# A two-layer graph attention kernel: edge chunks in pairs instead of one by one, each pair's gathers in a row

**Profile.** The page is one execution under the profiler, slowest core; times in us unless marked ns, Lnnn a source line. Parts: engine busy times, 40 slices in busy tenths (PEclk is TensorE's granted clock), DMA queues, the critical chain, the costliest instruction groups (busy, mean ns, idle before and its releaser), DMA issues. The chain is left out here.

```text
span 4268.7 us, 63382 instructions
## 1 busy us (share of the span) xinstructions
PE 2755.5 (65%) x9790; PEld 1923.7 (45%) x9790; DVE 3523.7 (83%) x12390; ACT 2244.4 (53%) x7167; POOL 3085.1 (72%) x3189
## 2 busy tenths in 40 slices
PE   6566666666666666666655666666665656566665
PEld 5444444444444444444433444444443434344444
DVE  5588888888888888888857888888888888888887
ACT  4445555555555555555544555555554545555545
POOL 3277777777777777777747777777777777777774
PEclk9877777777777777777777777777777777777777
DMA  7455555555555555555535555555555555555553
GB/s 220 153 146 150 149 149 149 150 150 150 149 150 150 148 150 150 149 150 150 149 98 150 161 165 164 165 165 166 162 164 165 164 164 164 165 165 164 166 162 104
DMA packets 342190, 661.78 MB, mean 155 GB/s; under 512 B 99106, under 2 KB 211530, under 8 KB 341914
## 3 DMA queue, kind: packets, MB, share of 16 engines
q0 software_dynamic: 151056, 429.17, 36.8%
q1 hardware_dynamic: 128952, 172.16, 13.2%
q10 hardware_dynamic: 62018, 59.05, 4.0%
HBM read 597.44 MB, written 62.65 MB: 155 GB/s over the span
## 5 line engine op out<-in xcount | busy, mean ns | idle before, releaser
L510 POOL DMA_INDIRECT rows_all<-table,edge x3136 | 3044.1, 971 | 1128.5 <-issue 1123.9
L1158 PE MATMUL bank<-rows_all,onehot 128*128 128x264 f32 x6272 | 1931.2, 469 | 22.6 <-DVE rows_all L880 5.5
L1158 PEld LDWEIGHTS bank<-rows_all,onehot 128*128 128x128 f32 x6272 | 1438.6, 236 | 482.8 <-issue 183.1
L581 ACT ACTIVATE rows_all<-rows_all 128x64 f32<-128x64 f32 x3584 | 878.2, 336 | 3.7
L1139 PE MATMUL bank<-ident,ahead 128*4 128x128 f32 x224 | 72.9, 326 | 995.8 <-DVE behind L896 963.9
L880 DVE TENSOR_TENSOR rows_all<-rows_all,bank 128x768 f32<-128x768 f32 (+1 forms) x672 | 658.5, 1035 | 0.0
L1168 PE MATMUL bank<-total,heir 128*128 128x264 f32 x448 | 272.2, 711 | 404.4 <-DVE total L1005 386.4
L1139 PEld LDWEIGHTS bank<-ident,ahead 128*4 128x4 f32 x224 | 18.4, 82 | 1067.5 <-DVE ahead L894 729.6
L905 DVE TENSOR_TENSOR onehot<-bank,dloc 128x1792 f32<-128x1792 f32 x224 | 453.5, 2024 | 7.8
L594 ACT ACTIVATE share<-node_d 128x8 f32<-128x8 f32 x224 | 46.7, 209 | 758.9 <-DVE node_d L966 758.9
L628 ACT ACTIVATE row<-bank 128x264 f32<-128x264 f32 x112 | 43.7, 391 | 661.5 <-PE bank L1184 661.5
(11 more groups left out here) (167 smaller groups left out, 3619.4 us busy)
## 6 DMA issues: line engine op xcount, KB each, us to landing
dst_b<-dst_row SPq DMA_DIRECT2D x224, 448.0 KB, 4.0
rows_all<-table,edge POOLq DMA_INDIRECT x3136
self_row<-table SPq DMA_DIRECT2D x224, 132.0 KB
table<-row ACTq DMA_DIRECT2D x113, 132.0 KB
x_row<-in_x_dram SPq DMA_DIRECT2D x112, 128.0 KB, 2.1
out_dram<-y_out ACTq DMA_DIRECT2D x112, 128.0 KB
act_pad<-act_o ACTq DMA_DIRECT2D x112, 128.0 KB, 2.6
table<-row ACTq DMA_DIRECT2D x24, 528.0 KB, 3.7
```

The lines of the kernel that those rows point to most:

```text
L510: nc.gpsimd.indirect_dma_start(out=G[u][:, j, :], out_offset=None, in_=table[L][0:N, :], in_offset=bass.IndirectOffsetOnAxis(ap=index[:, j ...
L581: last = nc.scalar.activation(G4[t.u][:, j, h, 0:C], G4[t.u][:, j, h, 0:C], ACT.Copy, scale=G4[t.u][:, j, h, C:C + 1])
L1158: last = nc.tensor.matmul(bank[3 + t.half][:, 0:ROW], onehot[t.half][:, j, :], G[t.u][:, j, :], start=(j == 0), stop=(j == SLOTS - 1))
```

**Timings so far.**

| | before |
|---|---|
| median of 3 runs | 4268.45 us (4267.33 to 4276.52) |
| profiled execution | 4270.49 us, span 4268.7 us |
| TensorE busy | 2755.5 us (65%) |
| VectorE busy | 3523.7 us (83%) |
| ScalarE busy | 2244.4 us (53%) |
| GpSimd busy | 3085.1 us (72%) |
| DMA | 661.78 MB, mean 155 GB/s |

**Reference program.**

```python
# N = 12500 nodes, E = 200000 edges sorted by dst, H = 4 heads, C = 64 channels
def _gat_layer(h_in, W, a_s, a_d, b, src, dst, n):
    h = (h_in @ W).reshape(n, Hh, Cc)
    alpha_s = jnp.sum(h * a_s, axis=-1)
    alpha_d = jnp.sum(h * a_d, axis=-1)
    e = jax.nn.leaky_relu(alpha_s[src] + alpha_d[dst], 0.2)
    m = jax.lax.stop_gradient(jax.ops.segment_max(e, dst, num_segments=n))
    ex = jnp.exp(e - m[dst])
    alpha = ex / jax.ops.segment_sum(ex, dst, num_segments=n)[dst]
    out = jax.ops.segment_sum(h[src] * alpha[:, :, None], dst, num_segments=n)
    return out.reshape(n, Hh * Cc) + b
src = jnp.concatenate([edge_index[0], loops])   # every node also has an edge to itself
dst = jnp.concatenate([edge_index[1], loops])
h = gelu(_gat_layer(x, W0, ...))                # x: relu of the layernorm of the input
h = gelu(_gat_layer(h, W1, ...))
result = input + h
```

**Patch.** Two steps form a pair, and each engine runs one body per pair. GpSimd issues the 28 gathers of a pair in a row into one of two buffers of a pair, after the sums of the pair before the last. TensorE's sums of a pair come in the same body as its scans and weighing, and the node work on them in the body after. TensorE no longer does the hand-over: each window's totals are stored to DRAM and the heir's row is read back. The transposes between the scans of edges and of partitions go from TensorE to VectorE. VectorE's operations on small tiles are taken for both steps at once where no hand-over stands between them, and the means read the inverse and the bias from PSUM.

```diff
-    PARTS = [(0, 4), (4, 7), (7, 10), (10, SLOTS)]
-    DVE_PARTS = 3
+    PS = 2 * SLOTS
+    PAIRS = NB // 2
+    PARTS = [(0, 4), (4, 9), (9, SLOTS), (SLOTS, 20), (20, PS)]
+    DVE_PARTS = 4
+    PRE = 4
...
+            def hand_over(t, k):
+                sp.wait_ge(s["total_ready"], t.step(k, 0))
+                nc.sync.sem_inc(hands_begun, 1)
+                sp.dma_start(hand[k][0:P, :], total[:, k].rearrange("p h c -> p (h c)")).then_inc(s["hand_stored"][k], 16)
+                heir = sp.value_load(steps_i[0:1, T_HEIR, bass.ds(t.first + k, 1)], min_val=0, max_val=P)
+                sp.wait_ge(s["hand_stored"][k], t.k * 16 + 16)
+                nc.sync.sem_inc(hands_begun, 1)
+                sp.dma_start(old_row[0:1, 1 - k], hand[k][bass.ds(heir, 1), :]).then_inc(s["old_landed"][1 - k], 16)
...
+            def sp_body(stored_, multiplied, finished, landed, known_):
+                if known_:
+                    load_edges(known_)
+                    load_nodes(known_)
+                if finished:
+                    load_inputs(finished)
+                    hand_over(finished, 0)
+                if known_:
+                    load_own(known_, 0)
+                    load_own(known_, 1)
+                if finished:
+                    hand_over(finished, 1)
...
-                    for u in range(NB):
-                        t = Step(pool, L, r, rounds_, u, counts)
-                        pool.wait_ge(s["sum_done"], t.done(4))
-                        pool.wait_ge(s["edge_landed"][u], t.landed(16))
+                    for v in range(PAIRS):
+                        t = Pair(pool, L, r, rounds_, v, counts)
+                        pool.wait_ge(s["sum_done"], t.done(2))
+                        pool.wait_ge(s["edge_landed"][v], t.landed(32))
                         nc.gpsimd.sem_inc(gathers_begun, 1)
-                        index = edge[u][:, E_SRC, :].bitcast(I32)
-                        for j in range(SLOTS):
-                            nc.gpsimd.indirect_dma_start(
-                                out=G[u][:, j, :], out_offset=None, in_=table[L][0:N, :],
-                                in_offset=bass.IndirectOffsetOnAxis(ap=index[:, j:j + 1], axis=0)).then_inc(s["landed"][u], 16)
+                        for k in range(2):
+                            index = edge[v][:, k, E_SRC, :].bitcast(I32)
+                            for j in range(SLOTS):
+                                nc.gpsimd.indirect_dma_start(
+                                    out=G[v][:, k * SLOTS + j, :], out_offset=None, in_=table[L][0:N, :],
+                                    in_offset=bass.IndirectOffsetOnAxis(ap=index[:, j:j + 1], axis=0)).then_inc(s["landed"][2 * v + k], 16)
...
+            def ends_to_rows(t):
                 dve.wait_ge(s["ahead_ready"], t.done(0))
                 dve.wait_ge(s["behind_ready"], t.done(0))
+                dve.wait_ge(s["ends_t_ready"], t.done(1))
+                nc.vector.tensor_copy(ends[:, 0:2, 0:H], ahead[:, :, SLOTS - 1].rearrange("p (s h) -> p s h", h=H))
+                nc.vector.tensor_copy(ends[:, 2:4, 0:H], behind[:, :, 0].rearrange("p (s h) -> p s h", h=H)).then_inc(s["ends_ready"], 1)
                 dve.wait_ge(s["known_ready"], t.done(1))
                 nc.vector.tensor_tensor(run_max[:], ahead[:], behind[:], ALU.max).then_inc(s["run_ready"], 1)
+                dve.wait_ge(s["carry_ready"], t.done(1))
+                nc.vector.tensor_copy(runs[:, 0:1], runs[:, 2 * P:2 * P + 1]).then_inc(s["prior_ready"], 1)
+                dve.wait_ge(s["ends_ready"], t.done(0))
+                dve.wait_ge(s["rows_h_ready"], t.done(1))
+                nc.vector.transpose(ends_t[:].rearrange("p b w -> p (b w)"), ends[:].rearrange("p b w -> p (b w)")).then_inc(s["ends_t_ready"], 1)
+                dve.wait_ge(s["of_node_ready"], t.step(1, 0))
+                dve.wait_ge(s["run_ready"], t.done(0))
+                dve.wait_ge(s["max_ready"], t.done(1))
+                nc.vector.tensor_tensor(known[:], run_max[:].rearrange("p (s h) t -> p s h t", h=H)[:, :, :, 0:SLOTS], of_node[:, :, 0], ALU.max
+                                        ).then_inc(s["known_ready"], 1)
+                dve.wait_ge(s["ends_t_ready"], t.done(0))
+                dve.wait_ge(s["a_ready"], t.done(1))
+                dve.wait_ge(s["b_ready"], t.done(1))
+                for q in range(QUADS):
+                    last = nc.vector.tensor_copy(rows_h[:, :, q * SQ:(q + 1) * SQ], ends_t[q * SQ:q * SQ + H, :, :])
+                last.then_inc(s["rows_h_ready"], 1)
...
+            def carries_back(t):
                 dve.wait_ge(s["a_ready"], t.done(0))
                 dve.wait_ge(s["b_ready"], t.done(0))
-                dve.wait_ge(s["carryT_done"], t.done(1))
-                nc.vector.tensor_tensor(carry[:], runs[:].rearrange("h (k g) -> h k g", k=2)[:, :, 0:P], mark[t.u][:, M_X:M_Y + 1, :], ALU.add
-                                        ).then_inc(s["carry_ready"], 1)
+                dve.wait_ge(s["carry_t_ready"], t.done(1))
+                run = runs[:].rearrange("h (a g) -> h a g", a=2)[:, :, 0:2 * P].rearrange("h a (s q i) -> h q a s i", s=2, i=SQ)
+                m = mark[t.h][:, M_X:M_Y + 1].rearrange("h a s (q i) -> h q a s i", i=SQ)
+                for q in range(QUADS):
+                    last = nc.vector.tensor_tensor(carry[q * SQ:q * SQ + H].rearrange("h (a s) i -> h a s i", s=2), run[:, q], m[:, q], ALU.add)
+                last.then_inc(s["carry_ready"], 1)
+                dve.wait_ge(s["carry_ready"], t.done(0))
+                dve.wait_ge(s["reach_ready"], t.step(1, 1))
+                nc.vector.transpose(carry_t[:].rearrange("p b w -> p (b w)"), carry[:].rearrange("p b w -> p (b w)")).then_inc(s["carry_t_ready"], 1)
...
+                for k in range(2):
+                    dve.wait_ge(s["dst_landed"][k], t.k * 16 + 16)
+                    dve.wait_ge(s["node_ready"], t.step(k, 0))
+                    dve.wait_ge(s["ad_done"], t.done(1))
+                    nc.vector.tensor_scalar(onehotT[k][:].rearrange("d t e -> d (t e)"), dst_b[k][:], node[:, k:k + 1], None, ALU.is_equal
+                                            ).then_inc(s["onehotT_ready"], 1)
...
+                nc.vector.tensor_tensor(scaled[:].rearrange("p s (h c) -> p (s h) c", h=H), summed[:], wide(inv.rearrange("p s h -> p (s h)"), 2, C), ALU.mult
+                                        ).then_inc(s["scaled_ready"], 1)
+                dve.wait_ge(s["scaled_ready"], t.done(0))
                 dve.wait_ge(s["act_ready"], t.done(1))
-                    last = nc.vector.scalar_tensor_tensor(out=mean_o[:, h * C:(h + 1) * C], in0=summed[:, h, :], scalar=inv[:, h:h + 1],
-                                                          in1=bias[:, t.L, h * C:(h + 1) * C], op0=ALU.mult, op1=ALU.add)
-                last.then_inc(s["mean_ready"], 1)
+                nc.vector.tensor_tensor(mean_o[:], scaled[:], wide(bias_p, 1, 2), ALU.add).then_inc(s["mean_ready"], 1)
...
-            def dve_body(stored_, finished, weighed, landed, known_):
+            def dve_body(stored_, multiplied, finished, landed, known_):
+                if multiplied:
+                    residual(multiplied)
                 if finished:
-                    node_shares(finished)
-                if weighed:
-                    falls(weighed)
+                    maxima_of_nodes(finished)
+                    node_shares(finished, 0)
                 if landed:
-                    take_values(landed)
-                    scan_runs(landed)
-                    run_maxima(landed)
                     logits_of_edges(landed)
                 if finished:
-                    node_totals(finished)
-                if weighed:
+                    node_totals(finished, 0)
+                if landed:
+                    scan_runs(landed)
+                    ends_to_rows(landed)
+                    scan_partitions(landed)
+                if finished:
+                    node_shares(finished, 1)
+                if landed:
+                    carries_back(landed)
+                    falls(landed)
+                if finished:
+                    node_totals(finished, 1)
+                if landed:
+                    one_hots_of_edges(landed)
                     for nth in range(DVE_PARTS):
-                        weigh(weighed, nth)
-                if landed:
-                    scan_partitions(landed)
+                        weigh(landed, nth)
                 if finished:
                     node_means(finished)
                 if known_:
+                    if not landed:
+                        load_bias(known_)
                     one_hots_of_nodes(known_)
                     logit_parts(known_)
...
-            def hand_over(t):
-                pe.wait_ge(s["total_ready"], t.done(1))
-                pe.wait_ge(s["heir_ready"], t.done(1))
-                pe.wait_ge(s["old_part_ready"], t.done(1))
```

(119 more changed lines are left out.)

575 lines of the change are left out of this document (303 added, 272 removed).

**Forecast.** The prediction took GpSimd's gathers to bound the kernel between the dense stage and the end. It summed 4268 - 35 (gather delays) + 10 (draining and hand-over) = 4243 us, 8 times in 10 between 4205 and 4300 us.

**Effect.** Run time went up by 3.3%.

The changed kernel takes 4413.32 us (median of 8 runs, 4407.49 to 4419.57) against 4271.36 us for the kernel before in the same runs: the ratio is 1.0333, 95% interval [1.0322, 1.0344]. It is slower by 3.3%, and 4413 us lies outside the range of 4205 to 4300 us.

A forecast was written before the change was run, and what follows sets the result against it.

The forecast's parts named there:

- GpSimd's gathers bound the kernel before: Between the dense stage and the end: one gather follows the other every 1.25 us, with no wait for sums or indices.
- should stay under 35: VectorE's work per pair: about 30 us before, some 2 us saved by merged instructions, so under 35 us and GpSimd doesn't wait.
- the sums of a pair are done 28 to 30 us after its rows land: Slack of the two pair buffers: sums done 28 to 30 us after landing, within 35 us of the next pair's gathers.
- half of some 70 us of delays of single gathers go: Gathers slowed beside VectorE's mean_o instructions on SBUF operands: half of about 70 us of delays vanish, -35 us.
- draining pairs and the DRAM hand-over add 10 us: Between the layers and after the last gather: about 5 us more at each, +10 us.
- The way to the other side that the prediction named: VectorE's serial chain needs 36.5 us a pair, not 35.7; GpSimd waits, +90 us, about 4360 us; slower by over 0.2%: 0.26.

**Why the prediction was wrong.**

The main cause, shown: in the changed kernel the gathers no longer bound it. VectorE and TensorE wait for each other in a closed loop of 36.7 us a pair, where GpSimd's gathers need 35.6 us. TensorE's sums of a pair (15.0 us in one burst) begin only after VectorE's first weighing, and VectorE's next body begins with the node work on those sums, 21.6 us ahead of its next weighing. With half of the gathers left out the period stayed (36.7 and 37.0 us); with one 2 us instruction moved behind the first weighing it fell to 35.6 and 35.9 us and the kernel from 4413 to 4302.5 us; with the burst shortened by 2.3 us it fell to 35.5 and 36.0 us and the kernel to 4313 us; with 2 us added ahead of the weighing the kernel took 4615 us. This loop accounts for 109 of the 144 us.

What made the loop longer is, at least in part, the order in VectorE's body. In the kernel before, VectorE did the scans across partitions and the one-hots of the next step behind the weighing, beside TensorE's sums of this step, and then waited 1.29 us for the sums:

```profile
1504.23 5.02 PE L1158 MATMUL bank<-rows_all,onehot 128*128 128x264 f32 x14
...
1505.73 0.46 DVE L919 TENSOR_TENSOR_SCAN runs<-mark,runs,bank 4x128 f32<-4x128 f32 x1
...
1509.98 1.50 PE L1158 MATMUL bank<-rows_all,onehot 128*128 128x264 f32 x6
...
1510.32 2.02 DVE L905 TENSOR_TENSOR onehot<-bank,dloc 128x1792 f32<-128x1792 f32 x1
...
1511.62 2.05 PE L1158 MATMUL bank<-rows_all,onehot 128*128 128x264 f32 x8
...
1513.71 0.16 DVE L937 TENSOR_SCALAR weight<-bank 128x4 f32<-128x4 f32 x1 [1.29 <-PE bank L1158]
```

The change puts the scans across partitions and both one-hots of a pair (3.9 us) ahead of the weighing that TensorE waits for. With half of the gathers left out of either kernel, VectorE waits for the sums 2.4 us in two steps before and 5.8 us in a pair after. That this order costs is shown for one of the one-hots, by moving it back behind the first step's weighing; how much the scans' place and the pairing by itself cost was not measured apart.

Point by point:

- That GpSimd's gathers bound the kernel before. Right: with half of them left out the kernel before took 149 us less. But the room below them was small, 1.5 us in the first layer and 0.8 us in the second for two steps of 35.6 and 35.9 us. The prediction took no measure of it from the trace; it only weighed 28 to 30 us against 35.
- That VectorE, busy for about 30 us a pair less 2 us saved, "should stay under 35", and that GpSimd then doesn't wait. This is the step that failed. The size was right, 158.08 us in 200 are 28.9 us a pair; the conclusion was not. A busy share says what an engine does, not how long a loop through two engines is. VectorE is idle for 5.8 us while TensorE ends the burst, and this idle time can't be used, since all that follows in its order hangs on the sums.
- That the sums of a pair are done 28 to 30 us after its rows land, within the 35 us that two buffers leave. The size holds where the gathers bound: with the one-hot moved, 30.2 to 31.8 us pass from the end of a pair's last gather to VectorE's first node work on its sums, some 2 us of them until the rows are there. In the changed kernel it doesn't hold. The pair whose last gather ended at 1494.21 was taken up by VectorE at 1499.14 and its sums were done at 1530.39 us, 31.3 us after that and 36.2 us after the gather; GpSimd had ended the next pair's gathers at 1530.04 and found the buffer still in use. The test looked at one pair's way through and not at when VectorE can take up the next pair, which is the 31.3 us and 5.3 us of node work and logits more, 36.6 us.
- That half of some 70 us of delays of single gathers go, -35 us. Next to nothing of it came: a gather takes 971 ns in the mean before and 969 ns after. In the run with the one-hot moved, in which GpSimd bounds again, the period is 35.55 and 35.93 us, and it was 35.62 and 35.93 us for two steps before. The delay beside the means did shrink: the gather at 1506.79, beside four of their instructions on SBUF operands, took 1.45 us before, and the one at 1520.14, beside the means from PSUM, takes 1.03 us after. But the delays moved to other instructions: a gather at 1502.22 takes 1.33 us beside the scans across partitions.
- That draining pairs and the DRAM hand-over add 10 us. Mis-sized: it was 19 us between the layers and 17 us at the end, 36 us. The run with the one-hot moved stays 28 us above the kernel before at the same period: 15 us of them are between its layers (61.2 us for 46.0) and 11 us at its end (55.8 for 44.5). At the end of the changed kernel the last hand-over is waited for with nothing beside it:

```profile
4393.21 0.29 SPq L437 DMA_DIRECT2D old_row<-hand  x1
4394.44 0.17 DVE L1131 TENSOR_SCALAR no_old<-old_row 128x4 f32<-128x4 f32 x1 [3.33 <-DMA old_row<-hand]
```

- The way to the other side that the prediction named, a serial chain of VectorE of 36.5 us a pair with the DRAM hand-over in it, came true in its main point: 36.7 us. But the chain goes through TensorE's sums too, 15.0 us of it. It was priced at 90 us where 109 came, and the 36.5 us had no sum behind them. Rows for such a sum stood in the trace of before: TensorE's sums in bursts of 5.02, 1.50 and 2.05 us a step, 17 us for two, and VectorE's instructions. The hand-over's waits are 67 us of VectorE's time; without them the kernel took 4327.6 us, 86 us less.

TensorE's clock has a part in the loop's length. In the changed kernel TensorE stands idle for 17.87 us ahead of the burst of 1515.36; the granted clock is 0.50 (the level of 1.2 GHz) over the burst's first 3 us, 0.70 over the next 3 us and 1.00 (2.4 GHz) after that, and the burst takes 15.03 us. With six products of zeros ahead of it the granted clock is 1.00 from its start, and it takes 12.70 us. The Trainium skill, "TensorE: Matmul & The Clock Gate", section "Part 1: The HAM clock gate", says that "the default state is throttled, and activity releases the throttle"; the trace agrees. The slow start is not new: in the kernel before the granted clock is 0.50 from 1504.2 to 1507.2 us, at the start of a burst of its own. New is that the burst lies on what sets the period.

**What to carry to other kernels.**

When steps are merged or a stage is drawn closer, write down the loop that leads from an engine's result back to its next start, with durations from the rows, and compare it with the period of the engine that bounds; the busy share can't tell. Here VectorE was idle for 16% of a pair and had no room at all. In such a loop look at the order within a body and not only at the amount of work: what the other engine doesn't wait for goes behind what it waits for. Here one 2 us instruction behind the weighing instead of ahead of it was worth 111 us, with the work unchanged. If only a small room lies below the engine that bounds, an experiment that halves its work shows how small.

**What the runs showed of the hardware.**

- Added work on TensorE made the kernel 101 us faster (4413 to 4313 us), by having the granted clock up when the burst that counts begins: 2.3 us a pair, with 4.6 us of products of zeros before it.
- A gather that issues beside VectorE's work on SBUF operands may take longer than its 0.95 us. In the kernel after this is one gather of 1.33 us in nearly every pair, beside the scans across partitions:

```profile
1501.02 0.94 DVE L1033 COPY rows_h<-ends_t 4x128 f32<-4x128 f32 x4
1502.06 0.74 DVE L1043 TENSOR_TENSOR_SCAN runs<-mark,runs,rows_h 4x256 f32<-4x256 f32 x1
1502.22 1.33 POOL L595 DMA_INDIRECT rows_all<-table,edge  x1 [0.30 <-issue]
```

  The Trainium skill, "SBUF — State Buffer", section "SBUF: two separate sides", says that GpSimd can't write the descriptors of its DMAs while VectorE holds the port pair that the two share, and names fp32 copies from SBUF to SBUF as an instance. In the trace the gather that runs beside such copies (from 1500.89) takes 1.03 us and the one beside the scans 1.33 us, but no run here takes one of them away, so which instruction does it stays open.
- Storing 132 KB of totals and reading one row back takes from 1535.81 (issue of the store) to 1540.30 (VectorE's first use), 4.5 us, in the kernel after. It was hidden but for 67 us of waits in 224 hand-overs; with VectorE no longer waiting for the row the kernel took 86 us less.
